# The burst of maxima moved behind the weighted sums in each step of an attention loop

### What does this kernel compute?

```python
q_r = jnp.einsum('bshq,hqr->bhsr', q_big, W_qr)
k_r = jnp.einsum('bld,hdr->bhlr', kv_rope, W_kr)
scores = jnp.einsum('bhsr,bhlr->bhsl', q_r, k_r)
attn = jax.nn.softmax(scores, axis=-1)
ctx_c = jnp.einsum('bhsl,bld->bhsd', attn, kv_rope)
ctx_lat = jnp.einsum('bhsd,hkd->bshk', ctx_c, w_kc_kv)
out = ctx_lat.reshape(b, s, H * K) @ Wo.T
```

### What was edited?

In the step, the two blocks that issue the maxima stand behind the weighted sums (`p_kv`), and so behind the projection, the keys' transposes, the query matmuls and `max_row`, where these fall on the same step. Before, they stood right behind the scores.

```diff
                         pe.matmul(ps_s[0:r, j % 2, :], k_hl[par][:, c], qq[p % 4][:, 0, :], start=True, stop=False)
                         pe.matmul(ps_s[0:r, j % 2, :], k_hx[par][:, c], qq[p % 4][:, 1, :], start=False, stop=True).then_inc(st_done, 1)
 
-                        if ahead and t < KT - EARLY:
-                            if t + EARLY == MX_TAIL:
-                                pe.wait_ge(in_qq[(p + 1) % 2], QQ_DMAS * ((g + 1) // 2 + 1))
-                            maxima_slot(par if p < NP - 1 else 1 - par, p + 1, g + 1, t + EARLY)
-                        if t >= KT - EARLY and not (last(n) and p >= NP - 2):
-                            if t == KT - EARLY:
-                                pe.wait_ge(qh_done, g + 3)
-                                if p == NP - 2:
-                                    pe.wait_ge(kt_copied, n * 2 + 4)
-                                    pe.wait_ge(in_ku, n * 32 + 64)
-                            maxima_slot(par if p < NP - 2 else 1 - par, p + 2, g + 2, t - (KT - EARLY))
-
                         if p == 2 and t == 0 and not first(n):
                             project(1 - par, n * NP - 1, (1,))
...
                         elif t > LAG + 1:
                             p_kv(n, par, p, t - LAG)
+                        if ahead and t < KT - EARLY:
+                            if t + EARLY == MX_TAIL:
+                                pe.wait_ge(in_qq[(p + 1) % 2], QQ_DMAS * ((g + 1) // 2 + 1))
+                            maxima_slot(par if p < NP - 1 else 1 - par, p + 1, g + 1, t + EARLY)
+                        if t >= KT - EARLY and not (last(n) and p >= NP - 2):
+                            if t == KT - EARLY:
+                                pe.wait_ge(qh_done, g + 3)
+                                if p == NP - 2:
+                                    pe.wait_ge(kt_copied, n * 2 + 4)
+                                    pe.wait_ge(in_ku, n * 32 + 64)
+                            maxima_slot(par if p < NP - 2 else 1 - par, p + 2, g + 2, t - (KT - EARLY))
                         if t == 12:
```

### Where does the old version spend its time?

How to read it: one execution, slowest core, us unless ns; L and a number is a source line. 1 busy time by engine, 2 the same in 40 slices (tenths; PEclk the granted TensorE clock), 3 DMA queues, 4 the chain that set the end, 5 groups by cost and what they waited for, 6 DMA issues and landing times.

```text
span 1046.8 us, 33973 instructions
## 1 busy us (share of the span) xinstructions
PE 977.1 (93%) x14406; PEld 624.3 (60%) x14406; DVE 897.5 (86%) x1161; ACT 666.9 (64%) x1263; POOL 811.8 (78%) x538
## 2 busy tenths in 40 slices
PE   5789999999999999999999999999999999999581
PEld 3446666666666666666666666666666666666350
DVE  7789899798979898898979897988979887888558
ACT  2666766576657676676657665776657665766423
POOL 0579978897879889797879788987889786878623
PEclk9999999999999999999999999999999999999555
DMA  9321111111111111011101110111101130110002
GB/s 332 137 66 27 38 34 43 19 37 29 43 22 37 32 39 31 23 37 27 43 21 37 34 41 22 27 32 33 43 19 38 33 108 20 29 21 13 2 1 81
DMA packets 78989, 45.83 MB, mean 44 GB/s; under 512 B 43311, under 2 KB 75374, under 8 KB 78390
## 3 DMA queue, kind: packets, MB, share of 16 engines
q1 hardware_dynamic: 68150, 37.10, 13.7%
q10 hardware_dynamic: 10688, 6.56, 2.2%
HBM read 17.27 MB, written 2.10 MB: 18 GB/s over the span
## 4 chain that ended last, share of the span: by engine, by line
PE 85%; DVE 7%; ACT 2%; issue 2%; DMA 2%; ACTq 1%; SPq 0%; DVEq 0%
PE ps_s L866 17%; PE ps_s L867 16%; PE ps_o L781 10%; PE ps_m L724 9%; PE ps_o L784 9%; PE ps_o L791 9%; PE ps_x L712 4%; PE ps_x L808 4%; DMA plo_all<-wkr_t_dram 1%; PE ps_x L746 1%; ACTq L515 1%; PE ps_x L837 1%; ACT big L553 1%; DVE xnt L1182 1%; PE ps_m L732 1%
## 5 line engine op out<-in xcount | busy, mean ns | idle before, releaser
L229 POOL TENSOR_TENSOR plo_all<-big 128x1024 f16<-128x1024 f32 x320 | 615.1, 1937 | 147.7 <-ACT big L553 145.5
L553 ACT ACTIVATE big<-ps_s 128x512 f32<-128x512 f32 x768 | 450.8, 597 | 258.1 <-PE ps_s L867 223.6
L1078 DVE TENSOR_REDUCE mx<-ps_m 128x2 f32<-128x1024 f32 x384 | 452.1, 1217 | 55.7 <-PE ps_m L724 52.9
L866 PE MATMUL ps_s<-qq,k_hl 128*128 128x512 f16 (+1 forms) x832 | 316.1, 380 | 6.9 <-ACT big L553 6.2
L867 PE MATMUL ps_s<-qq,k_hx 128*128 128x512 f16 (+1 forms) x832 | 315.3, 379 | 0.0
L781 PEld LDWEIGHTS ps_o<-k,big 128*128 128x128 bf16 x3072 | 180.9, 98 | 131.1 <-issue 23.3
L791 PE MATMUL ps_o<-k,plo_all 128*128 128x65 f16 x3072 | 218.3, 193 | 1.6 <-DVE plo_all L229 0.8
L781 PE MATMUL ps_o<-k,big 128*128 128x65 f16 x3072 | 219.0, 193 | 0.2 <-DVE ctx_m L1107 0.2
L784 PE MATMUL ps_o<-k,big 128*128 128x64 f16 x3072 | 219.1, 193 | 0.0
L229 DVE TENSOR_TENSOR plo_all<-big 128x512 f16<-128x512 f32 x128 | 159.9, 1249 | 0.8 <-ACT big L553 0.8
L791 PEld LDWEIGHTS ps_o<-k,plo_all 128*128 128x128 f16 x3072 | 144.6, 97 | 1.8 <-DVE plo_all L229 0.9
(11 more groups left out here) (189 smaller groups left out, 926.8 us busy)
## 6 DMA issues: line engine op xcount, KB each, us to landing
qq<-q_hi SPq DMA_DIRECT2D x128, 32.0 KB, 1.9
qq<-q_hi ACTq DMA_DIRECT2D x128, 32.0 KB, 1.9
qq<-q_lo SPq DMA_DIRECT2D x128, 32.0 KB, 1.9
tables<-kv_dram SPq DMA_DIRECT2D x8, 384.0 KB
xs<-x_dram SPq DMA_DIRECT2D x4, 512.0 KB, 13.1
big<-wq_dram SPq DMA_DIRECT2D x1, 2048.0 KB, 14.6
big<-wo_t_dram SPq DMA_DIRECT2D x1, 2048.0 KB, 18.4
tables<-d_w_dram SPq DMA_DIRECT2D x2, 1024.0 KB, 7.0
```

Of the source, the lines that this page charges most:

```text
L229: eng.tensor_tensor(lo[0:r, c], p[0:r, c], hi[0:r, :], ALU.subtract).then_inc(done, 1)
L553: act.activation(probs(t)[0:r, :], ps_s[0:r, (p * KT + t) % 2, :], ACT.Exp, scale=1.0 / SC).then_inc(p_done, 1)
L866: pe.matmul(ps_s[0:r, j % 2, :], k_hl[par][:, c], qq[p % 4][:, 0, :], start=True, stop=False)
L1078: dve.tensor_reduce(mx[:, col:col + 9:8], ps_m[:, i:i + 2, :], AX.X, ALU.max).then_inc(mx_read, 1)
```

### How long did it take before?

| | before |
|---|---|
| median of 3 runs | 1049.08 us (1048.99 to 1051.51) |
| profiled execution | 1048.68 us, span 1046.8 us |
| TensorE busy | 977.1 us, 93% |
| VectorE busy | 897.5 us, 86% |
| GpSimd busy | 811.8 us, 78% |
| ScalarE busy | 666.9 us, 64% |
| TensorE's share of the chain that ended last | 85% |

### What was expected?

The prediction took TensorE, a run of matmuls laid end to end, to bound the kernel. Its sum was 1049.1 - 1 (earlier row copy) + 0.5 (VectorE's extra work), about 1048.6 us, between 1043.0 and 1054.0.

### Faster or slower?

Change in run time: +0.19%.

The kernel after takes 1051.92 us (median of 20 runs, 1051.24 to 1053.22) against 1049.46 us (median of 20, 1048.90 to 1051.82) of the kernel before. The ratio is 1.0019, with a 95% interval of 1.0013 to 1.0025: slower by about 2.0 us (0.0019 x 1049.46). The two medians lie 2.5 us apart; both figures are within the 1.4 to 2.6 us that the interval gives.

The account below looks back on a forecast made before the run.

Parts of the forecast that it names:

- TensorE sets the pace, and its work is unchanged: Inside the loop: TensorE is busy 9 tenths or more in almost every slice; the change adds and removes no matmul.
- Each burst pays the same handover wherever it stands: TensorE, four maxima matmuls: about 0.10 us behind a burst whatever follows; entry behind short sums assumed the same.
- The strongest slower way that was named: Handover from sums to a burst longer by 0.05 us, two moved bursts in each of 64 pairs: 6.4 us, 1055.5 us.
- The third burst does not move: The burst in the step that has no sums keeps its place; no time was put on it.
- The row of maxima would be in time although it is sent before the burst: Step with the first burst: row sent at 514.84, negated maximum ready 0.65 us ahead, so a usual pair doesn't stall.
- An earlier copy of the row on ScalarE would save about 1 us: ScalarE copies the row half a microsecond earlier, saving perhaps 1 us of TensorE's 6.2 us of waits for exponentials.
- Pairs in which VectorE has extra work could lose as much as the copy saves: Pairs with extra VectorE work could lose about as much as the earlier row copy saves, perhaps 1 us; +0.5 in the sum.

### Why was the prediction right in its range and wrong in its direction?

**The main cause.** The change made the kernel 0.19% slower, about 2 us, because of one burst in each batch from the second on: that of step 1 in the third pair of heads. VectorE works in program order, and there its reduction of the burst stands ahead of its sum of the projected output. The sum frees the bank into which the query matmuls of step 3 write. With the burst 0.36 us later (the three groups of weighted sums, 0.12 us each), the reduction, the sum and the queries come later by as much, and TensorE stands still: 7 batches, +0.36 or +0.37 us in each at that step, less 0.07 to 0.09 in five of them at step 6, 2.56 - 0.38 = 2.2 us. Moving this burst alone in the old kernel gave 1052.08 us against 1049.44 (ratio 1.002, 1.0011 to 1.003); moving all the others and not this one gave 1049.61; and moving them all with VectorE's sum put ahead of the reduction gave 1049.32 (both ratios 1.0002, 0.9993 to 1.0011).

**TensorE sets the pace, and its work is unchanged: right.** The busy time is 977.1 us before and 977.7 after, and a usual pair of heads takes 13.17 us in both.

**Each burst pays the same handover wherever it stands: right.** The forecast took 0.10 us behind a burst whatever follows, and assumed the entry behind the short sums to be like that behind scores. After, a burst takes 0.54 us as before and the scores behind it 0.32 instead of 0.22. Its start comes about 0.1 us later than usual behind scores (0.31 us where 0.22 is usual) and behind sums (0.22 where 0.12 is usual) alike. The strongest slower way that was named, an entry dearer by 0.05 us in 128 bursts (1055.5 us), did not occur. The Trainium skill, "TensorEngine Tiling (Array Packing)", section "Key Properties", states that a change of the tiling mode drains TensorE; the trace agrees, with about 0.1 us behind each burst in halves of 64 rows, before scores (0.32 against 0.22) and before sums (0.23 against 0.12). No run here tells a drain from another reason for these delays.

**The third burst does not move: nearly right.** In the sixth pair of the first seven batches the transposes of the next batch's keys stand at step 6, and there the burst now follows them. It costs nothing: the step differs by 0.01 us in six of these batches, and in batch 4 it is 0.35 us shorter, as two transfers that ScalarE issues took 0.35 us less there (the last section tells of them).

**The row of maxima would be in time although it is sent before the burst: right.** The negated maximum was forecast to be ready 0.65 us ahead in a usual pair; it was ready 0.55 us ahead, and the wait for it is 1.4 us in all, once, before and after.

**An earlier copy of the row on ScalarE would save about 1 us: wrong.** ScalarE's waits for the row fell from 12.8 us in 63 times to 3.0 us in one, as its own list shows, before

```profile
ACT qq L436 <- PE ps_x L746: 12.8, 63, 3.0
```

and after

```profile
ACT qq L436 <- PE ps_x L746: 3.0, 1, 3.0
```

but with all bursts moved except the one that costs, the time was 1049.61 us against 1049.44, with TensorE's waits for exponentials 5.5 us against 6.2. The row is copied at step 10, while all 17 of TensorE's waits for exponentials before (6.2 us) and all 19 after (8.0 us) stand in front of the scores of steps 6 and 7. ScalarE, busy 64% of the span, got time back where TensorE was not waiting for it.

**Pairs in which VectorE has extra work could lose as much as the copy saves, in the sum +0.5 us: the step that failed.** VectorE's extra work was named, but for the wrong wait and at too small a price. The forecast checked one reader of what VectorE makes, the row of maxima at step 10, where half a microsecond of slack was given up and enough was left. What VectorE does behind its reduction of the burst of step 1, and who waits for that, was not checked at all. The price fell there, two steps later, at a bank that VectorE frees, and it is 2.2 us. That this place had no slack could have been read from the trace before: there the query matmuls started 0.41 us behind the second half of the scores (310.63 - 310.22), where work usually follows such a half by 0.22 us, and 0.06 us behind the end of VectorE's sum (309.89 + 0.68 = 310.57). They already waited for the sum, by 0.2 us, and so the whole 0.36 us of the later burst reached TensorE. The list of waits of before does not show it, because matmuls overlap and the modelled end of the one before (310.22 + 0.38 = 310.60) covers the wait. With the sum put ahead of the reduction that step was 0.21 us shorter than before the change. With what was measured for these two terms the forecast would be 1049.1 + 0 + 2.2 = 1051.3 us instead of 1049.1 - 1 + 0.5. The measured 1051.92 us lies in the forecast range of 1043.0 to 1054.0, but the kernel is slower beyond its interval where a little faster was forecast; that the range held owes more to its width than to the terms of the sum.

### What carries over to other kernels?

When an operation is moved later on an engine that sets the pace, follow what its reader does next: in an engine that works in program order, everything behind that reader moves as well, and each buffer freed there has to be checked against the slack of who waits for it, in the rare steps (once per batch here) as in the usual ones. A usual step that costs the same says nothing of the rare ones; look there for matmuls that already start late. The remedy here was to reorder the reading engine: work whose inputs are ready goes ahead of a wait (the sum ran in the five microseconds in which VectorE stood idle). It gave the old time back, 1049.32 us, and no more: the 0.21 us gained per batch was lost again, in five of the seven batches, at the next wait, for ScalarE.

### What did the runs show of the hardware that was not expected?

The time in which ScalarE issues a transfer of the queries varies widely within one execution. Its DMA issues at line 515 of after, in ns (minimum, median, maximum):

```profile
L515 ACTq DMA_DIRECT2D qq<-q_hi x128: 467/558/1854, 41.2 to 931.8; - x128
```

The median is 556 ns before and 555 to 558 in the three experiments, with maxima of 1857 before and 1538 to 1955 there. ScalarE issues two of them at step 4 of a pair, one behind the other, and the next exponential comes behind both. At one place, the second pair of batch 4, ScalarE's timeline shows them and that exponential, before:

```profile
522.51 1.58 ACTq L515 DMA_DIRECT2D qq<-q_hi  x2
524.47 1.09 ACT L553 ACTIVATE big<-ps_s 128x512 f32<-128x512 f32 x2 [1.37 <-PE ps_s L867]
```

and after:

```profile
523.48 2.17 ACTq L515 DMA_DIRECT2D qq<-q_hi  x2
526.03 1.09 ACT L553 ACTIVATE big<-ps_s 128x512 f32<-128x512 f32 x2 [1.96 <-PE ps_s L867]
```

The two issues take 0.59 us longer (2.17 - 1.58), ScalarE's idle time ahead of the exponential grows by 0.59 (1.96 - 1.37), and step 6 of this pair, from its scores to those of step 7, is longer by 0.59. So it is at all ten places where step 6 differs between the two traces by more than 0.1 us (from -0.60 to +0.85): the pair of issues and step 6 differ by the same amount within 0.01 us in seven of them, and in the other three, where TensorE had no such wait before, step 6 differs by 0.14 or 0.15 us less than the issues, the slack that was there. Outside the third pair of heads the traces of the other three kernels show the same relation. What makes an issue long was not tested and stays open. With +1.73 us in all the ten places are also part of why the one trace of after has 4.6 us more span than that of before (1051.4 against 1046.8), while the medians are 2.5 us apart.
